# Products without a reader in TensorE's waits, and the gate copied behind the first normal rows

**Profiler page.** One profiled execution on the slowest core, in us unless ns is written; L12 is line 12 of the kernel. 1 busy time (PEld: TensorE's weight loads), 2 busy tenths in 40 slices (PEclk: granted clock), 3 DMA queues, 4 the chain that ended last, 5 costly groups with the idle time before them and its releaser, 6 DMA issues. The chain is left out here.

```text
span 647.0 us, 8880 instructions
## 1 busy us (share of the span) xinstructions
PE 482.0 (74%) x2520; PEld 322.2 (50%) x2520; DVE 440.6 (68%) x1076; ACT 214.5 (33%) x460; POOL 150.1 (23%) x159
## 2 busy tenths in 40 slices
PE   3358599899889935977732389653898799999990
PEld 2143333343434323654521265313754799999960
DVE  5779696885959856889967736597587354454444
ACT  1221333333333313332200155264221355455520
POOL 3346100000010012122212000002101676775320
PEclk9975699999999957668755559856599999999997
DMA  6579500000000000000000000000970111111023
GB/s 199 64 144 194 72 1 4 2 0 3 0 5 9 1 1 0 1 0 0 1 0 1 0 2 0 0 2 0 291 230 5 46 48 45 48 41 36 23 78 120
DMA packets 34742, 27.74 MB, mean 43 GB/s; under 512 B 11212, under 2 KB 30231, under 8 KB 34581
## 3 DMA queue, kind: packets, MB, share of 16 engines
q1 hardware_dynamic: 31957, 22.63, 15.2%
q0 software_dynamic: 2752, 4.73, 2.7%
HBM read 20.91 MB, written 6.70 MB: 43 GB/s over the span
## 5 line engine op out<-in xcount | busy, mean ns | idle before, releaser
L818 ACT ACTIVATE attend_probs<-attend_ps_s 128x512 f32<-128x512 f32 x80 | 47.1, 595 | 69.1 <-PE attend_ps_s L682 56.7
L922 DVE SCALAR_TENSOR_TENSOR attend_probs<-attend_probs,attend_ps_l 128x512 f32<-128x512 f32 x70 | 47.8, 683 | 29.5 <-PE attend_ps_l L695 17.8
L705 PE MATMUL attend_ps_o<-attend_probs,attend_v_own 128*128 128x512 f32 x128 | 65.8, 595 | 0.3 <-DVE attend_probs L922 0.2
L2038 DVE TENSOR_TENSOR experts_hT<-experts_sg,experts_ps_u 128x512 f32<-128x512 f32 x39 | 26.8, 688 | 57.1 <-ACT experts_sg L1872 57.1
L1801 PE MATMUL experts_ps_g<-experts_xT,experts_c 128*128 128x128 f32 x312 | 60.5, 276 | 3.2 <-DVE experts_c L2031 1.6
L1802 PE MATMUL experts_ps_u<-experts_xT,experts_c 128*128 128x128 f32 x312 | 60.3, 275 | 0.0
L877 DVE TENSOR_REDUCE attend_top<-attend_ps_p 128x2 f32<-128x308 f32 x112 | 50.6, 476 | 1.8 <-PE attend_ps_p L666 0.6
L1699 POOL DMA_INDIRECT experts_x_in<-normal_tokens,experts_x_at x39 | 38.0, 974 | 54.1 <-DVE experts_x_at L2025 42.5
L1801 PEld LDWEIGHTS experts_ps_g<-experts_xT,experts_c 128*128 128x128 f32 x312 | 47.3, 192 | 3.6 <-ACT experts_xT L1868 1.8
L1704 POOL DMA_INDIRECT outputs_by_rank<-experts_y_sb,experts_y_at x39 | 39.2, 1005 | 36.4 <-ACT experts_y_sb L1877 21.6
L1802 PEld LDWEIGHTS experts_ps_u<-experts_xT,experts_c 128*128 128x128 f32 x312 | 47.4, 192 | 0.0
(11 more groups left out here) (378 smaller groups left out, 1022.1 us busy)
## 6 DMA issues: line engine op xcount, KB each, us to landing
experts_w<-in_L_ffn_w_e SPq DMA_DIRECT2D x2, 2048.0 KB
att_qs<-q_pieces SPq DMA_DIRECT2D x24, 128.0 KB, 7.9
experts_w<-in_L_ffn_w_e SPq DMA_DIRECT2D x8, 256.0 KB
experts_back<-outputs_by_rank SPq DMA_DIRECT2D x8, 256.0 KB, 5.0
q_pieces<-project_qp SPq DMA_DIRECT2D x4, 384.0 KB, 6.8
att_sel_f<-in_c_sel SPq DMA_DIRECT2D x1, 1280.0 KB, 5.4
all_x_res<-in_x SPq DMA_DIRECT2D x4, 256.0 KB, 3.6
normal_tokens<-experts_xn SPq DMA_DIRECT2D x4, 256.0 KB, 3.5
```

The lines of the kernel that those rows point to most:

```text
L705: nc.tensor.matmul(ps_o[:, half, :], v, probs[:, c % W, :], start=(c % TH == 0), stop=(c % TH == TH - 1)).then_inc(probs_used, 1)
L818: nc.scalar.activation(probs[:, c % W, :], ps_s[:, c % 2, :], ACT.Exp).then_inc(probs_ready, 1)
L922: nc.vector.scalar_tensor_tensor(probs[:, c % W, :], probs[:, c % W, :], 1.0, floor_bank(c, following), ALU.min, ALU.max).then_inc(probs_c ...
L2038: nc.vector.tensor_tensor(hT[:, r % R, :], sg[:, r % R, :], ps_u[:, r % 2, :], ALU.mult).then_inc(h_ready, 1)
```

**Old kernel.**

- time, median of three runs: 651.55 us (650.9 to 651.65)
- the profiled execution's own time: 648.83 us
- its span: 647.0 us
- busy: PE, DVE, ACT, POOL: 74%, 68%, 33%, 23%
- mean granted clock of TensorE: 0.837

**Reference program.**

```python
x = x + L0_xattn(layernorm(x), ctx)      # 16 heads
x = x + L0_ffn(layernorm(x))             # blockwise FP4
x = x + L1_xattn(layernorm(x), ctx)      # ternary weights, int8 activations
x = x + L1_ffn(layernorm(x))             # 8 experts, 2 per token, and 8 shared ones

def bitnet_linear(x, W, b):
    w_scale = max(mean(abs(W)), 1e-5)
    qW = sign(W) * (abs(W) > 0.5 * w_scale)
    i_scale = max(max(abs(x)), 1e-8) / 127.0        # one scale for the whole tensor
    return (clip(round(x / i_scale), -128, 127) @ qW.T) * (w_scale * i_scale) + b

def L1_xattn(text, dino):
    image = bitnet_linear(bitnet_linear(dino, W_d2v), W_img)
    fused = bitnet_linear(text, W_txt)
    for Wa in (W_att0, W_att1):
        kv = bitnet_linear(image, Wa); k = concatenate([kv, kv])
        fused = fused + 0.1 * softmax(fused @ k.T / sqrt(128)) @ k
    h = relu(bitnet_linear(concatenate([fused, mean(image)]), W_f1))
    return bitnet_linear(h, W_f2)

def L1_ffn(hidden):
    probs = softmax(hidden @ gate_W.T)              # the two best experts of a token
    return 0.5 * shared(hidden) + 0.5 * routed(hidden, top_2(probs))
```

**Change tried.** A helper issues n products of a bf16 identity with itself, repeated four times, 512 columns wide, into a PSUM tile that nothing reads before it is written again. It is called in three places: thirteen times ahead of the wait for k_free in the second round of keys, four times at the end of TensorE's program of the bit feed-forward, and five times at the start of its program of the experts. In the experts VectorE copies the gate's transposed weights behind the normal rows of the first batch and no longer ahead of them.

```diff
+def keep_busy(nc, ident_b, bank, n):
+
+    for _ in range(n):
+        nc.tensor.matmul(bank, ident_b[:], ident_b[:].unsqueeze(1).broadcast_to([P, 4, P]), start=True, stop=True)
...
             for r in range(2):
                 pe.wait_ge(a_free, 2 + r)
                 if r:
+                    keep_busy(nc, ident_b, ps_f[:].rearrange("p (n k) -> p n k", n=4), 13)
                     pe.wait_ge(k_free, 1)
...
                 last.then_inc(y_psum, 1)
+            keep_busy(nc, keep["ident_b"], ps_m[:].rearrange("p (n k) -> p n k", n=4), 4)
...
         @block.tensor
         def _(pe):
+            keep_busy(nc, keep["ident_b"], ps_x[:, 0, :].rearrange("p (n k) -> p n k", n=4), 5)
             pe.wait_ge(g_in, 16)
             nc.tensor.transpose(ps_w, gate_w[:], ident[0:E, 0:E]).then_inc(gw_psum, 1)
...
             statistics(v, ch, x_res, B - 1)
-            v.wait_ge(gw_psum, 1)
-            nc.vector.tensor_copy(gate_wT[:], ps_w).then_inc(gw_ready, 1)
             for b in range(B):
                 normal(v, b, xn, x_res).then_inc(xn_ready, 1)
+                if b == 0:
+                    v.wait_ge(gw_psum, 1)
+                    nc.vector.tensor_copy(gate_wT[:], ps_w).then_inc(gw_ready, 1)
```

**Effect.** The kernel needs nearly the same time, 0.27% less.

Over 22 executions of either kernel, taken in turn, the median is 648.25 us (646.73 to 651.70) against 650.47 us before. The ratio, which goes by the means of all executions (the medians alone would give 0.9966), is 0.9973 with a 95% interval of 0.9960 to 0.9986, so the change is faster by 0.27%, about 1.8 us, between 0.9 and 2.6 us. The profiled execution took 647.75 us, its span is 645.9 us, and its mean granted clock is 0.853 against 0.837.

A forecast was written before the change was run, and what follows sets the result against it. VectorE and TensorE answer each other in a chain, so shorter products help only where VectorE's next instruction waits. 1.5 + 0.5 - 4.5 = -2.5 us gave 649.0 us, between 645.0 and 653.8 us in 8 of 10 cases.

The forecast's parts named there:

- 1.5 us lost by the thirteen products in the bit inputs: Bit inputs: the thirteen hold up the second keys by 2 to 4 us, warmer products return 1 to 2 us.
- 0.5 us lost by the four at the end of the bit feed-forward: Behind the bit feed-forward: four products of about 1.9 us outlast VectorE's work and may delay the next stage 0.5 us.
- 4.5 us gained at the gate: Experts' transposes and logits: twice the clock for part of the stretch saves some 4 us; the sum takes 4.5.
- 0.2 us for the moved copy: Experts: the moved gate copy gives 0.2 us, said to be inside the gate's estimate.
- hold up the second keys by 2 to 4 us: Bit inputs: the thirteen start at 359.38 us and end between 363.5 and 365.5; TensorE was free until 361.65 us before.
- give 1 to 2 us back: Text projection and first scores: warmer products behind the thirteen return 1 to 2 us.
- the 0.47 us counted: Bit inputs: each of the thirteen at the low clock takes 0.47 us, so thirteen would take 6.1 us.
- the strongest way to a slower kernel: Clock falls before scores and logits, some 2.5 us of delays stay: 654.0 us; slower by over 0.2% had chance 0.27.

**Why the prediction came close, and which of its terms were mis-sized.**

The prediction was 649.0 us, 2.5 us under the kernel before: 1.5 us lost by the thirteen products in the bit inputs, 0.5 us lost by the four at the end of the bit feed-forward, 4.5 us gained at the gate, that is at the experts' transposes and logits. (Its text names some 4 us for the gate and 0.2 us for the moved copy, which its sum makes 4.5.) Measured were 648.25 us and a ratio of 0.9973, about 1.8 us. The direction held, and so did the mechanisms of these three terms, but the gain and the losses were both counted too high, and these two errors offset each other in part. One loss was left out. That the number came so close is partly luck: in the two traces all that lies behind the copy of the first keys sums to 0.8 us gained, and the 649.0 us was counted from a median of three runs, 651.55 us, where 22 executions gave 650.47 us.

The main cause of the gain is TensorE's full clock at the first transposes and logits. From the experts' first instruction to VectorE's maximum over the logits, the traces have 13.83 us before and 11.50 us with the change; the clock is 1.00 from 453.1 to 459.9 us, where it was 0.50 before. With the thirteen products alone that stretch was 13.88 us and the kernel took a ratio of 1.0027 (1.0008 to 1.0047) to the kernel before; the products at the gate and the moved copy turn this into 0.9973 (0.9960 to 0.9986). The moved gate copy is no part of it that could be told from zero: alone it gave a ratio of 0.9988 (0.9973 to 1.0003) and 13.74 us for that stretch.

The prediction said that the thirteen end between 363.5 and 365.5 us, hold up the second keys by 2 to 4 us, and give 1 to 2 us back. They took 5.55 us, 0.427 us each and not the 0.47 us counted, and ended at 364.65 us; the clock was 0.50 from 359.0 to 364.2 us. The Trainium skill's page "TensorE: Matmul & The Clock Gate" gives 426.7 ns from start to start at the low clock for 512 columns (section "Wait — 56ns, not 53.3ns?"), and the trace agrees. The copy of the second keys came 6.90 us behind that of the first, 3.97 us before, so 2.93 us late. Of these 2.1 us were given back up to the bit feed-forward, 1.0 in the text projection and 1.1 in the attention behind it, and 0.83 us stayed in the traces, less than the 1.5 us counted. Timed alone the thirteen cost 0.27% (0.08 to 0.47%, that is 0.5 to 3.1 us), which admits the 0.8 us and more. How much is given back went with the clock behind them: with the thirteen and nine products ahead of the gate it was full from 365.8 to only 369.1 us, where the change had it from 364.4 to 371.0 us, and 2.3 us stayed. In that company the kernel took a ratio of 0.9982 with the thirteen and 0.9956 without, but there the clock at the logits fell earlier too. From the keys to the bit feed-forward the thirteen were a loss in each trace that has them.

The four products held up the stage change by 0.33 us; 0.5 us was predicted.

The step that was mis-sized most is the gain at the gate, 4.5 us. It came to 2.33 us, because the clock fell at 459.9 us while half of the logits and the last transposes were still ahead. The prediction had named a fall of the clock ahead of the logits as the strongest way to a slower kernel, and that happened half. The size was right for a clock that holds: with nine products ahead of the gate and none in the bit inputs it was full through all logits, the stretch was 9.53 us, 4.3 us shorter than before, and the kernel took 646.36 us, a ratio of 0.9956 (0.9940 to 0.9971).

The loss left out of the sum lies behind the logits. There 0.67 us of the gain went again: the shared products started 1.62 us earlier (464.29 and not 465.91 us), but at the low clock, and the full clock came to them at about the same moment of the trace as before, just past 470 us. With nine ahead of the gate and none in the bit inputs they ran at the full clock from the first, and the stretch to the sorted names was 29.51 us, against 30.97 with the change and 30.30 before.

The parts do not add up. The gate's products without the thirteen made no difference, 0.9995 (0.9977 to 1.0013), the thirteen alone cost 0.27%, and both together gained 0.27%. In the trace without the thirteen the clock rose only while the five products ran and fell before the first logits, which then took as long as before (13.73 us for the stretch). A copy on VectorE without a use, in place of the thirteen, brought the clock and the logits of the change back in its trace (11.49 us). In both the experts start 94.92 us after the copy of the first keys, in the trace without the thirteen 94.35 us. So in these traces whether a rise of the clock meets the logits went with when the gate comes, and the thirteen move that moment by about 0.6 us. Without the thirteen the executions of one program split by their mean clock, 647.38 to 648.95 us at 0.842 to 0.845 and 649.32 to 652.33 us at 0.835 to 0.840; the 22 of the change do not split, all lying between 0.850 and 0.856. The Trainium skill says on the same page ("What's actually happening") that the window of the activity monitor runs freely and doesn't start with the kernel; the first program's split agrees with that, and the change's executions show no sign of it.

This is shown for single traces and not for the medians: with that copy the median was as before, ratio 1.0000 (0.9986 to 1.0015), and its traced execution was the fastest of twelve. So that the thirteen act in the change only as a delay is not shown. It stays open how often each program meets the rise, and whether the difference between the change and its gate part, whose intervals just overlap, is all of this kind. No run leaves out the four products alone, so their share in the rise of the clock is not known either.

**What to carry to other kernels.**

Products without a reader pay where their own time falls into a wait and the clock they raise still holds at the products that another engine waits for; read the granted clock there, not at the added products, and count what they push back (thirteen products of 0.427 us took 5.55 us in the bit inputs, where TensorE had 2.3 us free). Products behind the fall of the clock only cost: the traced execution with three more ahead of each group of logits took 655.15 us. Time parts of such a change apart and in company, over many executions, since a group of added products that just meets or misses the rise of the clock looks like an effect of whatever shifted it. One profiled execution shows the mechanism but not its frequency.

**What the runs showed of the hardware that was not expected.**

A TensorE that is busy all the time can stay at the low clock: with three added products ahead of each group of logits it was busy for 16.25 of 16.30 us at 0.50. One program's executions can fall into two groups by the clock: that kernel took 647.07 to 648.03 us in four executions with a mean clock of 0.850 to 0.853, and 652.76 to 656.12 us in eight of 0.835 to 0.840. The kernel before, with no product added, once had a mean clock of 0.855 and took 644.35 us, the fastest of its 36 executions in that series (the median was 649.64 us). And the clock outlasts waits for a while: with the change it was full from 453.1 to 459.9 us although TensorE was busy for only 4.54 us of that time.
